# conv3 with channels on the partitions and transposes back, and TensorE's work of a step ordered by array shape

**Profiler page.** The page is one execution under the profiler, slowest core; times in us unless marked ns, Lnnn a source line. Parts: engine busy times, 40 slices in busy tenths (PEclk is TensorE's granted clock), DMA queues, the critical chain, the costliest instruction groups (busy, mean ns, idle before and its releaser), DMA issues.

```text
span 182.0 us, 4384 instructions; the slowest of 8 cores (179.4 to 182.0 us)
## 1 busy us (share of the span) xinstructions
PE 159.3 (88%) x1410; PEld 92.1 (51%) x1410; DVE 144.7 (80%) x642; ACT 123.7 (68%) x261; POOL 83.6 (46%) x197
## 2 busy tenths in 40 slices
PE   7908869998999999999999999999999989666950
PEld 3304533554374655556374755646474737444730
DVE  0365599688989799897979899796999897999153
ACT  3034886769597969596978967686865666888420
POOL 8446550424507566481918467392826453052000
PEclk9995899999999999999999999999999999999685
DMA  5980174044050505232340304022222020221313
GB/s 113 250 286 10 45 189 120 3 152 151 7 147 8 148 4 145 100 104 62 111 138 37 120 0 150 6 103 51 102 49 101 5 103 0 104 87 74 142 51 152
DMA packets 6582, 16.98 MB, mean 93 GB/s; under 512 B 928, under 2 KB 2848, under 8 KB 6560
## 3 DMA queue, kind: packets, MB, share of 16 engines
q1 hardware_dynamic: 6272, 16.00, 27.7%
q10 hardware_dynamic: 288, 0.71, 1.6%
HBM read 7.13 MB, written 6.42 MB: 74 GB/s over the span
## 4 chain that ended last, share of the span: by engine, by line
PE 61%; ACT 14%; DVE 9%; DMA 7%; issue 4%; POOL 2%; SPq 1%; DVEq 0%; ACTq 0%; POOLq 0%
PE p L392 17%; PE pm L463 15%; PE p L409 10%; DMA x_sb<-x_dram 5%; PE p L367 5%; PE ph L449 5%; PE pt L350 4%; PE p L480 3%; ACT h_sb L580 3%; ACT win L568 3%; ACT zt_sb L554 2%; ACT z_sb L593 2%; ACT o_sb L607 2%; DMA win<-win 2%; PE ph L426 1%
## 5 line engine op out<-in xcount | busy, mean ns | idle before, releaser
L463 PE MATMUL pm<-h_sb,late_sb 123*126 123x256 f32 (+1 forms) x168 | 41.1, 369 | 5.8 <-ACT h_sb L634 5.8
L724 POOL TENSOR_SCALAR rs_sb<-stats 128x14 f32<-128x14 f32 x19 | 4.5, 237 | 75.2 <-DVE rs_sb L890 75.2
L392 PE MATMUL p<-win,late_sb 128*32 128x448 f32 x336 | 38.4, 547 | 0.5 <-DMA win<-win 0.4
L741 POOL TENSOR_SCALAR o_sb<-o_sb,rs_sb 128x128 f32<-128x128 f32 x68 | 36.6, 549 | 0.6 <-DVE feat L937 0.6
L626 ACT ACTIVATE h_sb<-ph 123x512 f32<-123x512 f32 (+1 forms) x39 | 20.3, 520 | 19.8 <-PE ph L449 19.6
L463 PEld LDWEIGHTS pm<-h_sb,late_sb 123*126 123x126 f32 x168 | 27.2, 195 | 10.3 <-ACT h_sb L634 6.8
L755 POOL TENSOR_SCALAR z_sb<-x_sb,rs_sb 128x128 f32<-128x128 f32 x56 | 28.5, 520 | 2.7 <-POOL rs_sb L728 2.7
L845 DVE BATCH_NORM_STATS2 stats<-x_sb 128x6 f32<-128x256 f32 x56 | 22.0, 411 | 7.4 <-DMA early_sb<-early_dram 5.6
L409 PE MATMUL p<-w_sb,h_sb 128*64 128x128 f32 x392 | 24.5, 276 | 0.9 <-ACT h_sb L580 0.7
L580 ACT ACTIVATE h_sb<-p,bn_bias,bn_scale 64x448 f32<-64x448 f32 x28 | 20.2, 721 | 6.7 <-PE p L392 6.0
L593 ACT ACTIVATE z_sb<-x_sb,rs_sb 128x128 f32<-128x128 f32 x42 | 18.2, 485 | 8.3 <-POOL rs_sb L728 8.3
(11 more groups left out here) (93 smaller groups left out, 237.5 us busy)
## 6 DMA issues: line engine op xcount, KB each, us to landing
x_sb<-x_dram SPq DMA_DIRECT2D x14, 448.0 KB, 4.0
out_dram<-o_sb SPq DMA_DIRECT2D x14, 448.0 KB, 2.5
win<-win SPq DMA_DIRECT2D x24, 114.0 KB, 2.9
late_sb<-late_dram ACTq DMA_DIRECT2D x1, 544.0 KB, 10.0
win<-win SPq DMA_DIRECT2D x4, 85.5 KB, 2.4
early_sb<-early_dram ACTq DMA_DIRECT2D x1, 145.0 KB, 6.0
```

The costliest lines, as they stand in the source:

```text
L392: last = nc.tensor.matmul(p2[32 * b:32 * b + 32, 0:NH].rearrange("p (k a) -> p k a", k=NK), v2_sb[:, h, dx + 1, HALF * o:HALF * o + HALF], ...
L463: last = nc.tensor.matmul(ph1[0:UNITS * U1, first:first + n], l1_sb[:, p], h0_sb[:, c, n * p:n * p + n], start=(p == 0), stop=(p == 1))
L741: last = nc.gpsimd.tensor_scalar(o_sb[:, v, j], o_sb[:, v, j], rs_sb[:, w, 2, NJ + j:NJ + j + 1], rs_sb[:, w, 1, NJ + j:NJ + j + 1], ALU.m ...
```

**Starting point.**

| what | value |
|---|---|
| time, median of 3 runs | 185.41 us (184.64 to 185.58) |
| the profiled execution's own time | 183.78 us |
| span of its slowest core (core 5) | 182.0 us |
| spans of the 8 cores | 179.4 to 182.0 us |
| mean granted TensorE clock, core 5 | 0.957 |
| TensorE (PE) busy | 159.3 us, 88% of the span |
| VectorE (DVE) busy | 144.7 us, 80% |
| ScalarE (ACT) busy | 123.7 us, 68% |
| GpSimd (POOL) busy | 83.6 us, 46% |
| chain that ended last: PE, ACT, DVE | 61%, 14%, 9% |

**Reference program.**

```python
def _L0_conv_ref(x, w1, ..., w3, g3, b3, m3, v3):    # x here is _ln_c(x)
    identity = x
    h = conv(x, w1);  h = relu(_bn(h, g1, b1, m1, v1))          # 128 -> 64, 1x1
    h = conv(h, w2, groups=32);  h = relu(_bn(h, g2, b2, m2, v2))  # 64 -> 64, 3x3
    h = conv(h, w3);  h = _bn(h, g3, b3, m3, v3)                # 64 -> 128, 1x1
    return relu(h + identity)
...
x = x + _L0_conv_ref(_ln_c(x), ...)
t = x as tokens
t = t + _L0_ffn_ref(_ln_t(t), Wa, ba, Ws, bs)   # flags, 3-layer pipeline of width 40, one-hot added to the channels
```

**Patch.** conv3 is computed as `w3.T @ h2` with the output channels on the partitions and the tokens as the moving side: two matmuls with 64 rows each (one for each half of h2) in place of 14 with 64 columns each. The relu before it becomes one instruction over 128 partitions. VectorE adds the batch norm's bias and the transposed normalised input (`zt_sb`) to it and writes `yc_sb`; TensorE transposes that back in 7 transposes (`turn_back`), and VectorE applies the relu and adds the image from PSUM as before from SBUF. The setup loses the bias row. TensorE's lists are put in another order, with blocks of one array shape together; in the steps up to 13 and from 14 on it is the same order now. ScalarE's lists follow: the first token-layer-1 output moves to the end of its own step, `base_act` is done a step later and behind `h0_out 0`, `normalise_act` a step earlier. VectorE's list from step 14 on takes the order of the steps before. GpSimd's work stays.

```diff
-        pyt = p1[0:NB * YROWS, 0:P]
+        pyt = p3[0:NB * YROWS, 0:P]
...
                 def conv3(g):
-                    pe.wait_ge(h2_ready, 2 * (g + 1))
+                    pe.wait_ge(h2_ready, g + 1)
...
-                        pe.wait_ge(x1_steps, 2 * g - 1)
+                        pe.wait_ge(x1_ready, g)
+
+                    shown = g - 4
+                    if shown >= 0:
+                        pe.wait_ge(yt_ready, shown + 1)
+                    for o in range(NO):
+                        rows = slice(CM * o, CM * o + CM)
+                        last = nc.tensor.matmul(p3[:, 512 * o:512 * o + NH], w3_sb[rows], h2_sb[rows], start=True, stop=True)
+                    last.then_inc(c3_psum, 1)
+
+                def turn_back(g):
+
+
+                    pe.wait_ge(yc_ready, g + 1)
                     for j in range(NJ):
-                        for o in range(NO):
-                            last = nc.tensor.matmul(p3[CM * o:CM * o + CM, P * j:P * j + P], h2_sb[:, j, o], w3_sb[:, o],
-                                                    start=True, stop=True)
-                    last.then_inc(c3_psum, 1)
+                        last = nc.tensor.transpose(p3[:, P * j:P * j + P], yc_sb[:, j], ident)
+                    last.then_inc(x1_psum, 1)
...
                     else:
                         at(step - 8, GROUPS, features)
-                        at(step - 5, GROUPS, conv2, 0)
                         at(step - 10, GROUPS, outputs)
                         at(step - 9, GROUPS, layer1, 2)
+                        at(step - 2, GROUPS, transpose)
                         at(step - 8, GROUPS, layer0, 0)
+                        at(step - 5, GROUPS, conv2, 0)
                         at(step - 5, GROUPS, conv2, 1)
-                        at(step - 2, GROUPS, transpose)
                         at(step - 5, GROUPS, conv2, -1)
+                        at(step - 9, GROUPS, layer2)
+                        at(step - 2, GROUPS, conv1)
+                        at(step - 5, GROUPS, conv3)
                         at(step - 8, GROUPS, layer0, 1)
-                        at(step - 9, GROUPS, layer2)
                         at(step - 8, GROUPS, layer1, 0)
-                        at(step - 5, GROUPS, conv3)
-                        at(step - 2, GROUPS, conv1)
+                        at(step - 5, GROUPS, turn_back)
                         at(step - 8, GROUPS, layer0, 2)
                         at(step - 8, GROUPS, layer1, 1)
...
                 def h2_out(g):
...
-                    for o in range(NO):
-                        rows = slice(CM * o, CM * o + CM)
-                        nc.scalar.activation(h2_sb[rows, :, o].rearrange("p j (a k) -> p j a k", k=NK),
...
+                    nc.scalar.activation(h2_sb[:].rearrange("p (j a k) -> p j a k", j=NJ, k=NK),
...
                     else:
-                        at(step - 3, GROUPS, win_out, 0)
-                        at(step - 8, GROUPS, base_act, 0)
-                        at(step - 8, GROUPS, base_act, 1)
-                        at(step - 9, GROUPS, h1_out, 0)
                         at(step - 8, GROUPS, ft_out)
-                        at(step - 2, GROUPS, normalise_act, 0)
-                        at(step - 2, GROUPS, normalise_act, 1)
                         at(step - 9, GROUPS, h1_out, 1)
+                        at(step - 2, GROUPS, zt_out)
                         at(step - 8, GROUPS, h0_out, 0)
-                        at(step - 3, GROUPS, win_out, 1)
+                        at(step - 1, GROUPS + BEHIND, roots)
+                        at(step - 9, GROUPS, base_act, 0)
+                        at(step - 9, GROUPS, base_act, 1)
+                        at(step - 1, GROUPS, normalise_act, 0)
                         at(step - 5, GROUPS, h2_out)
-                        at(step - 2, GROUPS, zt_out)
-                        at(step - 1, GROUPS + BEHIND, roots)
+                        at(step - 1, GROUPS, normalise_act, 1)
+                        at(step - 9, GROUPS, yt_out)
+                        at(step - 2, GROUPS, win_out, 0)
+                        at(step - 2, GROUPS, win_out, 1)
                         at(step - 8, GROUPS, h0_out, 1)
-                        at(step - 9, GROUPS, yt_out)
                         at(step - 8, GROUPS, h0_out, 2)
+                        at(step - 8, GROUPS, h1_out, 0)
...
                 def residual(g, part):
...
                     if part == 0:
                         dve.wait_ge(c3_psum, g + 1)
-                        nc.vector.tensor_tensor(z, p3[:, 0:NT], z, ALU.add).then_inc(x1_steps, 1)
+                        for o in range(NO):
+                            last = nc.vector.scalar_tensor_tensor(yc_sb[:, :, 64 * o:64 * o + 64],
+                                                                  p3[:, 512 * o:512 * o + NH].rearrange("p (j a) -> p j a", j=NJ),
+                                                                  bn_bias[:, BN_SCALE3:BN_SCALE3 + 1], zt_sb[:, v, :, 64 * o:64 * o + 64],
+                                                                  ALU.add, ALU.add)
+                        last.then_inc(yc_ready, 1)
                     else:
-                        dve.wait_ge(x1_steps, 2 * g + 1)
+                        dve.wait_ge(x1_psum, g + 1)
...
-                        nc.vector.scalar_tensor_tensor(o_sb[:, v].rearrange("p j c -> p (j c)"), z, 0.0, x_sb[:, v].rearrange("p j c -> p (j c)"),
-                                                       ALU.max, ALU.add).then_inc(x1_steps, 1)
+                        nc.vector.scalar_tensor_tensor(o_sb[:, v].rearrange("p j c -> p (j c)"), p3[:, 0:NT], 0.0,
+                                                       x_sb[:, v].rearrange("p j c -> p (j c)"),
+                                                       ALU.max, ALU.add).then_inc(x1_ready, 1)
```

More of the change, by code:

```diff
@@ L227, in build @@
         c3_psum = sem("c3_psum")
-        x1_steps = sem("x1_steps")
+        yc_ready = sem("yc_ready")
+        x1_psum = sem("x1_psum")
+        x1_ready = sem("x1_ready")
         feat_steps = sem("feat_steps")
@@ L334, in spread_conv3 @@
                     pe.wait_ge(setup_steps, BN3_DIAG)
-                    nc.tensor.matmul(p3[:, 0:2 * C], ones[:], diag[:], start=True, stop=True).then_inc(bn3_psum, 1)
+                    nc.tensor.matmul(p3[:, 0:C], ones[:], diag[:], start=True, stop=True).then_inc(bn3_psum, 1)
                 def transpose(g):
@@ L505, in _ @@
                         at(step - 5, GROUPS, conv3)
+                        at(step - 5, GROUPS, turn_back)
                     elif step < DRAINS:
+                        at(step - 8, GROUPS, features)
+                        at(step - 10, GROUPS, outputs)
+                        at(step - 9, GROUPS, layer1, 2)
+                        at(step - 2, GROUPS, transpose)
+                        at(step - 8, GROUPS, layer0, 0)
                         at(step - 5, GROUPS, conv2, 0)
-                        at(step - 8, GROUPS, features)
-                        at(step - 9, GROUPS, layer1, 2)
-                        at(step - 10, GROUPS, outputs)
                         at(step - 5, GROUPS, conv2, 1)
-                        at(step - 8, GROUPS, layer0, 0)
                         at(step - 5, GROUPS, conv2, -1)
-                        at(step - 2, GROUPS, transpose)
-                        at(step - 8, GROUPS, layer1, 0)
-                        at(step - 8, GROUPS, layer0, 1)
                         at(step - 9, GROUPS, layer2)
                         at(step - 2, KEEP_WARM, keep_warm)
+                        at(step - 2, GROUPS, conv1)
                         at(step - 5, GROUPS, conv3)
-                        at(step - 2, GROUPS, conv1)
+                        at(step - 8, GROUPS, layer0, 1)
+                        at(step - 8, GROUPS, layer1, 0)
+                        at(step - 5, GROUPS, turn_back)
                         at(step - 8, GROUPS, layer0, 2)
@@ L783, in fold_conv3 @@
                     dve.wait_ge(bn_folded, N_BN)
-                    nc.vector.tensor_scalar(diag[:, 0:C], ident, bn_scale[:, BN_SCALE3:BN_SCALE3 + 1], None, ALU.mult).then_inc(setup_steps, 1)
-                    nc.vector.tensor_scalar(diag[:, C:2 * C], ident, bn_bias[:, BN_SCALE3:BN_SCALE3 + 1], None, ALU.mult).then_inc(setup_steps, 1)
+                    nc.vector.tensor_scalar(diag[:], ident, bn_scale[:, BN_SCALE3:BN_SCALE3 + 1], None, ALU.mult).then_inc(setup_steps, 1)
                 def split_conv3(_):
-                    k = BN3_DIAG
                     dve.wait_ge(late_loaded, 16)
-                    dve.wait_ge(rings_cleared, N_CLEARED)
                     dve.wait_ge(bn3_psum, 1)
[L793 to L797, removed]
-                        nc.vector.tensor_copy(w3_sb[row:row + 1, o], p3[row:row + 1, C:2 * C]).then_inc(setup_steps, 1)
-                        nc.vector.memset(h2_sb[row:row + 1, :, o], 1.0).then_inc(setup_steps, 1)
```

(36 more changed lines are left out.)

58 lines of the change are left out of this document (22 added, 36 removed).

**Outcome.** New time over old: 1.2301, so slower.

The changed kernel takes 227.96 us (227.13 to 228.44) against 185.38 us for the kernel before: 1.2301 times as long, with a 95% interval of 1.2249 to 1.2354, or 42.6 us more. In its profiled execution the span of the slowest core is 225.3 us (before: 182.0).

A forecast was written before the change was run, and what follows sets the result against it. The prediction took TensorE to bound the middle, with VectorE's load as the limit. Eight full steps saving 0.5 us each and a 1.2 us loss in the last steps gave 185.4 - 4.0 + 1.2 = 182.6 us, range 178.6 to 186.4.

The forecast's parts named there:

- The step that failed: Middle of the kernel: TensorE, busy for all of a 10.21 us step, sets the pace, so its savings shorten the time.
- the last steps alone (1.2 us): Last steps: base_act now stands ahead of the last groups' yt_out and h0_out 1, a loss of 1.2 us.
- The terms of TensorE: Full steps: four fewer array shape changes save about 0.55 us; conv3 with turn_back takes about 1.65 us, replacing 1.68.
- A shape that stands alone: TensorE's order: a block alone in its array shape costs some 0.14 us more than one in a row.
- conv3 was put at 0.75 to 0.9 us: TensorE's conv3: its two 64-row matmuls take 0.75 to 0.9 us if they run side by side.
- turn_back at 0.82: TensorE's turn_back: it takes 0.82 us, like the 7 transposes.
- 0.1 was allowed: Between conv3 and turn_back: two VectorE instructions hide behind about 1.2 us of other matmuls, with 0.1 us of stall.
- conv3's new form: conv3 and turn_back: saves nothing by itself, about 1.65 us against 1.68 before.
- The rival that was named: conv3's two matmuls run in turn, adding 0.75 us to 14 groups, ending near 190 us; slower by over 0.5%: 0.18.

**Why the prediction was wrong.**

It forecast 182.6 us, from a full step of TensorE that falls from 10.21 to 9.7 us; 227.96 us were measured, and a full step of 14.01.

**The step that failed** is its first: TensorE sets the pace, being busy for the whole of a 10.21 us step while VectorE has 9.31 us of work and ScalarE 8.30, so what a step saves on TensorE is saved in the time. That takes it that the engines work side by side. They do so only while each engine's list lets them, and the diff rewrote ScalarE's list. The prediction priced this list for the last steps alone (1.2 us) and never asked what each of its instructions waits for.

**The main cause** is ScalarE's new order. `normalise_act` (the layer norm's scaling of a newer group) stands in the same step as `roots` of that group (the roots of its variances) and ahead of `h2_out` (the relu whose output conv3 reads) and `yt_out` (the copy that empties the PSUM bank conv3 writes). Between `roots` and `normalise_act` lie VectorE's inverse and GpSimd's scales, and VectorE comes to its part only after it has taken the conv3 of the step before. So conv3 (1.41 us), VectorE's list up to the scales (9.83), GpSimd's part of them (0.60) and ScalarE's `normalise_act`, `h2_out` and `yt_out` (2.17) follow one another, 14.01 us a step: a sum over four engines in place of the longest of them. With ScalarE's list alone mended in the changed kernel (`normalise_act` behind `h0_out 1`, and the old list in the first 6 steps), the time fell from 227.96 to 191.74 us and the step to 10.36; with this order of `roots` and `normalise_act` alone put into the kernel before, it rose from 184.5 to 241.56 us. That conv3 waits for the later of the two, `yt_out`, is only the last link: with `yt_out` moved ahead the kernel still took 217.57 us, since `h2_out` sits behind the same wait.

The Trainium skill, page "PSUM — Partial Sum Buffer", section "Engine vs sequencer instructions", says that the queues of ScalarE, VectorE and GpSimd are strictly first in, first out. The traces agree: `h2_out`'s matmuls had ended by 109.11 us, and it started only at 110.90 us, after the 1.94 us that ScalarE spent waiting for the scales of a `normalise_act` listed before it.

**Before the middle and behind it.** The change also rewrote ScalarE's list of the first 6 steps, where `normalise_act` and `win_out` (conv1's output) now stand a step earlier; the prediction has no term for it. This list lost 7.0 us on the slowest core: the first conv3 came at 38.56 us in place of 31.55, and with the old list of these steps at 31.21. The last part, from the last conv3 to the end, was to lose 1.2 us because the later `base_act` stands ahead of `yt_out` and `h0_out 1`. It lost 1.9 us between the slowest cores (32.20 us against 30.35), but these had different clocks in it (0.95 against 0.86); at like clocks it lost 3.6 (32.2 us at 0.95 against 28.6 at 0.96), three times the term. TensorE's waits there (1.54, 1.13 and 1.13 us) are for `h0_out`, which fits the reason given, but no run moved `base_act` alone.

**The terms of TensorE were nearly right.** A shape that stands alone was to cost 0.14 us: three conv2 blocks in a row take 2.28 us against three times the 0.89 of one alone, 0.13 less for each, and TensorE's work of a full step fell to 9.77 us where 9.7 was forecast. The Trainium skill, page "TensorEngine Tiling (Array Packing)", section "Tiling Modes", says that a change of the tiling mode drains the array, and this difference agrees with it. conv3 was put at 0.75 to 0.9 us and took 0.95, turn_back at 0.82 and took 0.82. But these savings were not time saved: once ScalarE's list is mended, 0.43 us of a step go to a wait for `h1_out 0` that the new order of TensorE makes and that the prediction did not see, and 0.15 us (0.1 was allowed) to turn_back's wait for VectorE, and the step, at 10.36 us, is no shorter than the 10.21 us before. That kernel is still 6.8 us slower than the kernel before it was run with (184.95 us): 3.6 us lie in the last part and about 4 between the first and the last conv3. A full step is only 0.15 us longer, so most of these 4 stand in the shorter steps at the start and the end; in three of the last ones conv3 waits 0.65 us for `yt_out`. How they divide among TensorE's order, `base_act` and the shared bank stays open.

**conv3's new form** was to be neutral. With it alone in the kernel before, the time was 188.65 us, 2.2% more: TensorE's own work is about the same, but it waits 6.1 us in all for VectorE's addition, whose two instructions take 1.27 us together, while the prediction kept the 1.08 of the one addition before. Its full steps were about as long as before (some 10.25 us) while VectorE had the changed list, and 10.66 to 11.18 behind that, with VectorE's list of before; so the cost hangs on the order as well as on the new form.

**The rival that was named**, the two 64-row matmuls one after the other with a time near 190 us (its own 10 us on top of 182.6 make 192.6), is not what happened: at a granted clock of 1.00 the pair takes 0.95 us, close to the 0.89 of a conv2 block with the same 448 columns, while one after the other they would take 0.75 us more by the prediction's own price. So they run side by side.

**What to carry to other kernels.**

With hand-written lists, work out for every instruction that is moved what it waits for, and whether that wait leads, over the other engines' lists, back to an instruction behind it in its own list one step before; such a ring makes a step as long as the sum of its links, whatever the busy times of the engines say. A producer and its consumer in one engine's list (here `roots` and `normalise_act`), with a trip over two other engines between, belong a step apart, or with enough independent work between them: with `normalise_act` behind `h0_out 1` the step fell from 14.01 to 10.36 us. What grouping like work saves on the busy engine is to be set against the waits that the grouping makes: here 0.44 us of TensorE's work in a step against 0.58 us of waits.

**What the runs showed of the hardware that was not expected.**

The ring also lowers TensorE's clock, and that lengthens the ring. In the changed kernel TensorE stood idle for 2.36 us before the conv3 at 98.66 us, and that block then took 1.37 us busy in place of 1.02; the granted clock of the step was 0.88, so it ran in part at 1.2 GHz and in part at 2.4. On another core of the same execution (core 2, from 108.09 us) a step with the same numbers of VectorE's, ScalarE's and GpSimd's instructions had a granted clock of 1.00 and took 12.96 us: the lower clock costs the ring about 1.05 us a step. Not every such wait is followed by it: behind the same 2.36 us of idle time the conv3 at 140.58 us took 1.02. In the kernel before with the order of `roots` and `normalise_act` changed alone, conv3's 14 pairs took 3.26 us after 3.09 us of idle time, against 1.75 us undisturbed, and the step had a granted clock of 0.81. conv3 is itself a link of the ring, and over the 14 groups of the slowest core it took 34.8 us there, against 24.5 in the kernel before and 16.3 in the changed one. That more than covers the 13.6 us by which this kernel (241.56 us) lies above the changed one.
